# Second attention: row maxima two units ahead instead of three, and their transposes moved to the first quarter of a step

## The chip, the cores and the metric

The kernel runs on the 8 cores of one Trainium2 chip. Each core computes 256 of the 2048 tokens (two cores share one batch element) and there is no exchange between cores. The metric is the device time of the slowest core in microseconds (us), lower is better.

## The reference

Four residual blocks stand one behind the other; the change is in the third.

```python
x = x + _L0_xattn_ref(_layernorm(x), ctx, ...)      # first cross attention
x = x + _L0_ffn_ref(_layernorm(x), ...)             # routed gelu feed-forward
x = x + _L1_xattn_ref(_layernorm(x), ctx, fside, fside, Wq, Wkv, Wout, bout)
x = x + _L1_ffn_ref(_layernorm(x), weight, bias)    # ternary weights
# _L1_xattn_ref, 32 heads of width 16, 512 keys:
q = apply_axial_rope(x @ Wq); k, v = split(ctx @ Wkv); k = apply_axial_rope(k)
logits = einsum('bqhd,bkhd->bhqk', q, k) / sqrt(16)
w = softmax(logits, axis=-1)
attn = einsum('bhqk,bkhd->bqhd', w, v);  return attn @ Wout + bout
```

## The kernel before

The kernel is written engine by engine; each engine runs its own list and waits on semaphores. TensorE (PE), VectorE (DVE), ScalarE (ACT) and GpSimd (POOL) work in the order written, and SyncE (SP) issues DMAs. The eight PSUM banks are handed round by a table (`psum_plan`), which goes through the list of events once and gives each event a bank and its turn in it: an event writes a bank only when all earlier users of that bank have been read (`wait_bank`).

The second attention works in 16 **units**, u = 0 to 15: two blocks of 128 tokens times 8 groups of 4 heads. What is done for a unit, by the names of the events:

- **S(u)**: PE transposes the unit's queries, which POOL staged in `qstg`, into bank 5; ACT copies them out as two stacks (`qst`, L782 and L783). On PE it is L577.
- **M(u,0..3)**: the scores of one head, 128 queries by 512 keys, in one matmul (L585), only to find their row maxima. DVE reduces each to a negated maximum (`nmx`, L1019). The M of all units in the steady part share banks 6 and 7 in turn.
- POOL splits the four maxima in a high and a low part (`split_maxima`, `nms`, L1162 and L1164) once all four are there.
- **R(u)**: PE transposes `nms` (L591) into bank 5, the same bank as S. ACT copies it out (`mrow`, L802), and SP issues two small DMAs that put it as extra rows into `qst` (L369), so that the scores come out with the maximum already subtracted.
- **QK(u,0..3)**: the scores again, transposed, 128 keys at a time for 4 heads (L607), into banks 0 and 1 in turn. ACT takes the exponential (`wt`, L809), so QK number n waits for the exponential of QK number n-2. QK(u,0) also waits for the DMAs of its rows.
- **AV(u)**: the product with the values (L618), then ACT's `ots` (L814), **O(u)** (L623) transposes it back and DVE divides. **T** (L636) transposes two units' outputs for the output product, **OP** (three matmuls, L382) is a quarter of that product. TW, TA, TS, OA, LM, LN, X3T, X4T, FF and QP are pieces of neighbouring work.

`attention_step(u)` sets the order of all engines in step u: it does QK of unit u, AV of unit u-1, O of unit u-2, and M of unit u+LEAD with S of unit u+LEAD+1. A part M(v,3) stands behind AV, next to last in a step, and QK(u,3) follows. `START` is what comes ahead of step 0. OP stands at the end of steps 4, 6, 8 and 10, then of 13 and 14. `POOL` goes through the units in its own order: `split_maxima(u)`, some rotation of queries, `query_stage(u + 4)`, and other pieces of work.

Of the kernel before, what the change touches and what calls it, by code (L numbers as in the profile page):

```python
# [24 lines left out]
B, S, D = 4, 512, 512  # L25
# [6 lines left out]
T = N // P  # L32
CT = S // P
KF = D // P
# [10 lines left out]
QUADS = H // 4  # L45
# [3 lines left out]
WT_RING = 2 * CT  # L49
STAGE_RING = 4  # L50
SCORE_BANKS = 2
LEAD = 3
WARM_UP = 10
KEEP_UP = 6
ATT_DVE = 3
# [9 lines left out]

def maxima_chunk(u):

    return [[("M", u, 0)], [("M", u, 1)], [("S", u + 1, 0), ("M", u, 2)], [("M", u, 3), ("R", u - 1, 0)]]


def attention_step(u):


    m = maxima_chunk(u + LEAD)
    order = m[0] + [("QK", u, 0)] + m[1] + [("QK", u, 1)] + m[2] + [("O", u - 2, 0), ("QK", u, 2)] + FILL_MID.get(u, [])
    order += [("AV", u - 1, 0)]
    order += m[3][:1] + [("T", i, k) for i in range(T) for k in range(KF) if u == QUADS * i + 2 * k + 3]
    order += m[3][1:] + [("QK", u, 3)] + FILL.get(u, [])
    if u + LEAD >= UNITS:
        order = [("QK", u, 0), ("QK", u, 1), ("O", u - 2, 0)] + FILL_MID.get(u, []) + [("AV", u - 1, 0)] + m[3][1:]  # L80
        order += [("T", i, k) for i in range(T) for k in range(KF) if u == QUADS * i + 2 * k + 3]
        order += [("QK", u, 2), ("QK", u, 3)] + FILL.get(u, [])
    return [e for e in order if e[0] in FILL_KINDS or 0 <= e[1] < UNITS]
# [4 lines left out]
FILL_MID = {3 + n: [("TW", 0, n)] for n in range(2 * KF)}  # L88
FILL_MID.update({13: [("OA", 0, 0)], 14: [("LN", 3, 0)], 15: [("X4R", 0, 0)]})
FILL = {1: [("TS", 0, 0)], 4: [("OP", 0, 0)], 6: [("OP", 0, 1)], 8: [("OP", 0, 2)], 10: [("OP", 0, 3)],  # L90
        13: [("LM", 0, 0), ("OP", 1, 0)], 14: [("X4T", 0, 0), ("OP", 1, 1)]}

START = [("LV", 2, 1), ("S", 0, 0), ("KC", 6, 0), ("M", 0, 0), ("S", 1, 0), ("KC", 7, 0), ("TA", 0, 0), ("M", 0, 1), ("LN", 2, 1),
         ("M", 0, 2), ("M", 0, 3)]
START += [("M", 1, 0), ("M", 1, 1), ("X3T", 1, 0), ("S", 2, 0), ("TA", 0, 1), ("M", 1, 2), ("R", 0, 0), ("TA", 0, 2), ("M", 1, 3),
          ("QP", 1, 0), ("X3R", 1, 0)]
START += [("M", 2, 0), ("S", 3, 0), ("TA", 0, 3), ("QP", 1, 1), ("M", 2, 1), ("M", 2, 2), ("R", 1, 0), ("M", 2, 3), ("QP", 1, 2),
          ("AZ", 0, 0)]
STEPS = [e for u in range(UNITS) for e in attention_step(u)]
STEPS += [("O", UNITS - 2, 0), ("AV", UNITS - 1, 0), ("O", UNITS - 1, 0), ("OP", 1, 2), ("T", 1, 3), ("OP", 1, 3), ("OA", 1, 0), ("LM", 1, 0), ("LN", 3, 1),  # L100
          ("FF", 0, 0), ("FF", 0, 1), ("HOT", 0, 0), ("X4T", 1, 0), ("X4R", 1, 0), ("FF", 1, 0), ("FF", 1, 1)]
# [3 lines left out]
def psum_plan():  # L105
# [12 lines left out]
    order += [("X3T", 0, 0), ("QP", 0, 1), ("KT", 2 * QUADS - 2, 3), ("KT", 2 * QUADS - 1, 1)]  # L118
    start = iter((2, 0, 6, 7) * LEAD)
    maxima = 0  # L120
    for kind, u, n in ATTENTION:
        if kind == "M":
            order.append((kind, (u, n), next(start) if u < LEAD else 6 + maxima % 2))
            maxima += 1
# [1147 lines left out]
```

## Time and profile before

| | us |
|---|---|
| median of 3 runs | 198.36 |
| lowest, highest | 197.77, 208.46 |
| the profiled execution | 198.06 |
| span of its slowest core (the one profiled) | 196.2 |
| spans of the 8 cores | 192.1 to 196.2 |
| PE busy in the span | 88% |
| DVE, ACT, POOL busy | 67%, 61%, 54% |

The span is the time from the first to the last instruction of a core; 1.9 us lie around it. The second attention's steps run from about 119 to 184 us of the span. Each kernel line named here is one of the kernel before.

### The profile page before, as it was taken

To read this page: it belongs to the slowest core of one execution; us is meant where nothing else is said; L and a number is where in the kernel's file an instruction comes from. 1 tells how busy PE (TensorE), PEld (TensorE's weight loads), DVE (VectorE), ACT (ScalarE), POOL (GpSimd) and SP (SyncE) were. 2 spreads that over 40 slices of the span, in tenths; PEclk is the share of its full clock that TensorE was granted. 3 is DMA by queue.
4 is the path that set the end of the run, shared out by engine and by line. 5 is a ranking of instruction groups with operands and counts; after the bars stand their busy time and mean duration, and the time that the engine had idled before them with its cause. 6 is when DMAs were issued, how large, how long until landed. Compare 5 with 4: busy or idle time off the path is not lost.

```text
span 196.2 us, 3854 instructions; the slowest of 8 cores (192.1 to 196.2 us)
## 1 busy us (share of the span) xinstructions
PE 172.5 (88%) x1386; PEld 141.3 (72%) x1386; DVE 131.8 (67%) x232; ACT 120.5 (61%) x241; POOL 106.7 (54%) x183
## 2 busy tenths in 40 slices
PE   7499769989999705999999878999999999999684
PEld 6178568869989605899877666878887878768463
DVE  1497975779599728741242988789898898753263
ACT  4127377156997504456832888989888798788310
POOL 3071794199999999253062977666765830013030
PEclk9958969999998865799999999999999999999999
DMA  6999500196653200042014300000000000000002
GB/s 118 297 272 345 214 2 3 37 346 261 217 197 124 107 2 0 3 127 87 0 23 194 107 1 1 4 1 5 3 4 3 6 1 4 1 6 4 0 10 97
DMA packets 4210, 15.85 MB, mean 81 GB/s; under 512 B 480, under 2 KB 1248, under 8 KB 2784
## 3 DMA queue, kind: packets, MB, share of 16 engines
q1 hardware_dynamic: 4192, 15.62, 23.9%
q8 instruction: 11, 0.18, 0.4%
q14 instruction: 7, 0.06, 0.1%
HBM read 15.02 MB, written 0.52 MB: 79 GB/s over the span
## 4 chain that ended last, share of the span: by engine, by line
PE 74%; issue 7%; DVE 7%; ACT 6%; DMA 4%; SPq 1%; POOL 1%; ACTq 0%; DVEq 0%; POOLq 0%
PE banks L382 37%; PE banks L585 8%; PE banks L607 8%; PE banks L618 8%; DMA ct<-in_ctx 4%; PE banks L432 2%; PE banks L500 2%; DVE xn L883 2%; DVE nmax L900 1%; PE banks L591 1%; PE banks L441 1%; ACT wt L809 1%; ACT kst L749 1%; PE banks L623 1%; PE banks L577 1%
## 5 line engine op out<-in xcount | busy, mean ns | idle before, releaser
L1019 DVE TENSOR_REDUCE nmx<-banks 128x1 f32<-128x512 f32 x64 | 42.3, 687 | 9.4 <-PE banks L585 8.3
L809 ACT ACTIVATE wt<-banks 128x512 f32<-128x512 f32 x64 | 35.8, 590 | 3.6 <-PE banks L607 2.1
L607 PE MATMUL banks<-qst,kst 128*128 128x256 f32 x128 | 27.9, 306 | 0.5 <-ACT wt L809 0.5
L585 PE MATMUL banks<-kst,qst 128*128 128x512 f32 x64 | 28.0, 449 | 0.3 <-DVE nmx L1019 0.2
L607 PEld LDWEIGHTS banks<-qst,kst 128*128 128x128 f32 x128 | 20.3, 189 | 5.4 <-ACT wt L809 2.8
L1076 POOL TENSOR_TENSOR rstd<-veps,small_sb 128x1 f32<-128x1 f32 x8 | 4.4, 552 | 27.2 <-DVE veps L875 27.2
L382 PE MATMUL banks<-x2h,w1h 128*128 128x256 f32 x64 | 18.7, 291 | 0.1
L382 PE MATMUL banks<-x2h,w1l 128*128 128x256 f32 x64 | 18.4, 288 | 0.0
L382 PE MATMUL banks<-x2l,w1h 128*128 128x256 f32 x64 | 18.4, 288 | 0.0
L618 PE MATMUL banks<-wt,va 128*17 128x128 f32 x512 | 17.1, 274 | 0.4 <-ACT wt L809 0.4
L749 ACT ACTIVATE kst<-banks 128x512 fp32r<-128x512 f32 x16 | 8.7, 598 | 11.8 <-PE banks L500 11.7
L1102 POOL TENSOR_TENSOR rbuf<-kr,sind 128x256 f32<-128x256 f32 x8 | 15.1, 1913 | 0.4
L585 PEld LDWEIGHTS banks<-kst,qst 128*128 128x128 f32 x64 | 11.9, 187 | 4.8 <-issue 2.8
L1162 POOL TENSOR_SCALAR nms<-nmx 128x4 fp32r<-128x4 f32 x16 | 3.2, 198 | 22.1 <-DVE nmx L1019 22.1
L618 PEld LDWEIGHTS banks<-wt,va 128*17 128x17 f32 x512 | 12.6, 97 | 2.7 <-issue 1.1
L500 PE MATMUL banks<-ident_r,kstg 128*128 128x128 f32 x64 | 6.7, 255 | 8.5 <-issue 8.5
L382 PE MATMUL banks<-w2h,gh 128*128 128x512 f32 x32 | 13.7, 427 | 0.1
L382 PE MATMUL banks<-w2l,gh 128*128 128x512 f32 x32 | 13.2, 413 | 0.0
L382 PE MATMUL banks<-w2h,gl 128*128 128x512 f32 x32 | 13.2, 412 | 0.0
L382 PEld LDWEIGHTS banks<-x2h,w1h 128*128 128x128 f32 x64 | 12.7, 198 | 0.5 <-issue 0.5
L500 PEld LDWEIGHTS banks<-ident_r,kstg 128*128 128x128 f32 x64 | 6.4, 145 | 9.2 <-issue 8.7
L1117 POOL TENSOR_SCALAR kstg<-kr 128x256 fp32r<-128x256 f32 x8 | 4.9, 609 | 15.0 <-PE banks L500 15.0
(182 smaller groups left out, 454.6 us busy)
## 6 DMA issues: line engine op xcount, KB each, us to landing
w1r<-in_w SPq DMA_DIRECT2D x4, 1024.0 KB, 13.7
w2r<-in_w SPq DMA_DIRECT2D x4, 1024.0 KB, 8.2
wkv<-in_wkv SPq DMA_DIRECT2D x2, 512.0 KB, 8.9
w1r<-in_l_wq SPq DMA_DIRECT2D x1, 1024.0 KB, 4.8
w2r<-in_l_wout SPq DMA_DIRECT2D x1, 1024.0 KB, 5.0
w2r<-in_l_wt SPq DMA_DIRECT2D x1, 1024.0 KB, 5.2
ct<-in_ctx SPq DMA_DIRECT2D x2, 256.0 KB, 4.8
x<-in_x SPq DMA_DIRECT2D x1, 512.0 KB, 8.3
```

Of the source, the lines that this page charges most:

```text
L382: mm = pe.matmul(dst, a_, b_, start=(first and n == 0), stop=(last and n == len(terms) - 1))
L432: tr = pe.transpose(dst[:, cols(k)], xn[:, i, cols(k)], ident)
L500: tr = pe.transpose(dst[:, cols(i)].bitcast(F32R), kstg[:, q % 2, i, 2 * pr:2 * pr + 2, :].rearrange("p h r -> p (h r)"), ident_r[:])
L585: pe.matmul(wait_bank(pe, "M", (u, n)), qst[:, u % RING, n // 2, n % 2, :], kst[:, 2 * q + n // 2, :], start=True, stop=True).then_inc(fil ...
L607: mm = pe.matmul(bank[number % SCORE_BANKS][:, pr * 2 * P:(pr + 1) * 2 * P], kst[:, 2 * q + pr, cols(n)], qst[:, u % RING, pr].rearrange(" ...
L618: mm = pe.matmul(bank[4][32 * h:32 * h + HD + 1, cols(u % 4)], va[:, k, 4 * q + h, :], wt[:, (CT * u + k) % WT_RING, cols(h)], start=(k == ...
L749: act.activation(kst[:, n, :], group(act, "KT", n), ACT.Copy).then_inc(emptied("KT", n), 1)
L809: act.activation(wt[:, number % WT_RING, :], bank[number % SCORE_BANKS], ACT.Exp, scale=float(HD) ** -0.5).then_inc(exp_done, 1)
L1019: dve.tensor_reduce(nmx[:, u, n:n + 1], group(dve, "M", (u, n)), AX.X, ALU.max, negate=True).then_inc(emptied("M", (u, n)), 1)
L1076: pool.tensor_tensor(rstd[:, n, i:i + 1], veps[:, n, i:i + 1], minus_half, ALU.pow).then_inc(ln_rstd, 1)
L1102: last = pool.tensor_tensor(r2[:, :, :, e], z2[:, :, :, 1 - e], sind[:, i, :, e].unsqueeze(1).to_broadcast([P, H, 2 * HALF]), ALU.mult)
L1117: pool.tensor_scalar(sv[:, :, :, 1, :], src, 1.0, 0.0, ALU.mult, ALU.add)
```

## The change

LEAD goes from 3 to 2. So step u computes M of unit u+2 and S of unit u+3, and M(2,0..3), S(3) and R(1) leave START; the first bank sequence (2, 0, 6, 7) serves two units instead of three. R(u+LEAD-1), which was R(u+2) behind M(u+3,3) and ahead of QK(u,3), becomes R(u+1), behind M(u+2,1) and ahead of QK(u,1). Steps without M are 14 and 15 instead of 13 to 15.

```diff
-LEAD = 3
+LEAD = 2
 def maxima_chunk(u):
-    return [[("M", u, 0)], [("M", u, 1)], [("S", u + 1, 0), ("M", u, 2)], [("M", u, 3), ("R", u - 1, 0)]]
+    return [[("M", u, 0)], [("M", u, 1), ("R", u - 1, 0)], [("S", u + 1, 0), ("M", u, 2)], [("M", u, 3)]]
...
     order += [("AV", u - 1, 0)]
-    order += m[3][:1] + [("T", i, k) for i in range(T) for k in range(KF) if u == QUADS * i + 2 * k + 3]
-    order += m[3][1:] + [("QK", u, 3)] + FILL.get(u, [])
+    order += m[3] + [("T", i, k) for i in range(T) for k in range(KF) if u == QUADS * i + 2 * k + 3]
+    order += [("QK", u, 3)] + FILL.get(u, [])
     if u + LEAD >= UNITS:
-        order = [("QK", u, 0), ("QK", u, 1), ("O", u - 2, 0)] + FILL_MID.get(u, []) + [("AV", u - 1, 0)] + m[3][1:]
+        order = [("QK", u, 0)] + m[1][1:] + [("QK", u, 1), ("O", u - 2, 0)] + FILL_MID.get(u, []) + [("AV", u - 1, 0)]
...
-          ("QP", 1, 0), ("X3R", 1, 0)]
-START += [("M", 2, 0), ("S", 3, 0), ("TA", 0, 3), ("QP", 1, 1), ("M", 2, 1), ("M", 2, 2), ("R", 1, 0), ("M", 2, 3), ("QP", 1, 2),
-          ("AZ", 0, 0)]
+          ("QP", 1, 0), ("X3R", 1, 0), ("TA", 0, 3), ("QP", 1, 1), ("QP", 1, 2), ("AZ", 0, 0)]
```

The order on PE before, from M(5,3) of step 2 to AV(2) of step 3 (`kst,qst` is M, `qst,kst` is QK, `nms` is R, `qstg` is S, `ots` is O, `wt,va` is AV):

```order
445 L585 MATMUL banks<-kst,qst 128x512
446 L591 MATMUL banks<-ident_r,nms 128x128 x2
447 L607 MATMUL banks<-qst,kst 128x256 x2
448 L585 MATMUL banks<-kst,qst 128x512
449 L607 MATMUL banks<-qst,kst 128x256 x2
450 L585 MATMUL banks<-kst,qst 128x512
451 L607 MATMUL banks<-qst,kst 128x256 x2
452 L577 MATMUL banks<-ident_r,qstg 128x128 x2
453 L585 MATMUL banks<-kst,qst 128x512
454 L623 MATMUL banks<-small_sb,ots 128x128
455 L607 MATMUL banks<-qst,kst 128x256 x2
456 L618 MATMUL banks<-wt,va 17x128 x16
```

The same place on PE after the change, from M(4,3) of step 2 to AV(2) of step 3:

```order
441 L583 MATMUL banks<-kst,qst 128x512
442 L605 MATMUL banks<-qst,kst 128x256 x2
443 L583 MATMUL banks<-kst,qst 128x512
444 L605 MATMUL banks<-qst,kst 128x256 x2
445 L583 MATMUL banks<-kst,qst 128x512
446 L589 MATMUL banks<-ident_r,nms 128x128 x2
447 L605 MATMUL banks<-qst,kst 128x256 x2
448 L575 MATMUL banks<-ident_r,qstg 128x128 x2
449 L583 MATMUL banks<-kst,qst 128x512
450 L621 MATMUL banks<-small_sb,ots 128x128
451 L605 MATMUL banks<-qst,kst 128x256 x2
452 L616 MATMUL banks<-wt,va 17x128 x16
```

Between M(v,3) and the R that carries the same unit v there was a whole step and the M of another unit; now there are QK(u,3), M, QK and M, and R and S, the two users of bank 5, stand with only QK(u,1) between them.

On ACT before, from the copies behind AV in one step to those in the next (`wt` is the exponential of a QK, `mrow` the copy behind R, `qst` those behind S):

```order
98 L814 ACTIVATE ots<-banks 128x128
99 L820 ACTIVATE ath<-banks 128x128
100 L802 ACTIVATE mrow<-banks 4x256
101 L809 ACTIVATE wt<-banks 128x512 x3
102 L782 ACTIVATE qst<-banks 64x2x128
103 L783 ACTIVATE qst<-banks 64x2x128
104 L809 ACTIVATE wt<-banks 128x512
105 L814 ACTIVATE ots<-banks 128x128
```

and after the change, in a step of the same kind:

```order
113 L812 ACTIVATE ots<-banks 128x128
114 L818 ACTIVATE ath<-banks 128x128
115 L807 ACTIVATE wt<-banks 128x512 x2
116 L800 ACTIVATE mrow<-banks 4x256
117 L807 ACTIVATE wt<-banks 128x512
118 L780 ACTIVATE qst<-banks 64x2x128
119 L781 ACTIVATE qst<-banks 64x2x128
120 L807 ACTIVATE wt<-banks 128x512
```

The copy `mrow` moved from ahead of the exponential of QK(u-1,3) to between those of QK(u,0) and QK(u,1).

In START on PE before, from M(2,0) to QK(0,0) (`w1,x2` is QP):

```order
404 L585 MATMUL banks<-kst,qst 128x512
405 L577 MATMUL banks<-ident_r,qstg 128x128 x2
406 L382 MATMUL banks<-w1h,x2h 128x512
407 L382 MATMUL banks<-w1l,x2h 128x512
408 L382 MATMUL banks<-w1h,x2h 128x512
409 L382 MATMUL banks<-w1l,x2h 128x512
410 L585 MATMUL banks<-kst,qst 128x512 x2
411 L591 MATMUL banks<-ident_r,nms 128x128 x2
412 L585 MATMUL banks<-kst,qst 128x512
413 L382 MATMUL banks<-w1h,x2l 128x512 x4
414 L585 MATMUL banks<-kst,qst 128x512
415 L607 MATMUL banks<-qst,kst 128x256 x2
```

and after, from the second quarter of QP(1) to M(2,2) of step 0:

```order
406 L380 MATMUL banks<-w1h,x2h 128x512
407 L380 MATMUL banks<-w1l,x2h 128x512
408 L380 MATMUL banks<-w1h,x2l 128x512 x4
409 L583 MATMUL banks<-kst,qst 128x512
410 L605 MATMUL banks<-qst,kst 128x256 x2
411 L583 MATMUL banks<-kst,qst 128x512
412 L589 MATMUL banks<-ident_r,nms 128x128 x2
413 L605 MATMUL banks<-qst,kst 128x256 x2
414 L575 MATMUL banks<-ident_r,qstg 128x128 x2
415 L583 MATMUL banks<-kst,qst 128x512
```

M(2,0..3), S(3) and R(1) stand no longer among the parts of QP(1) but in step 0.

## Rows read from the trace of the kernel before

**Rows 1.** Busy time by stretch: us, PE, PEld, DVE, ACT, POOL, clock, DMA share, GB/s

```profile
72.00:75.00 3.00, 0.00 (x0) 0.00 (x0) 2.87 (x3) 0.00 (x0) 2.92 (x4) 0.50 0.00 0
112.00:118.00 6.00, 4.67 (x26) 3.78 (x27) 5.19 (x9) 5.32 (x16) 4.88 (x19) 1.00 0.00 1
136.30:140.70 4.40, 4.40 (x54) 3.61 (x53) 3.63 (x8) 3.50 (x10) 3.67 (x11) 1.00 0.01 3
```

**Rows 2.** Chain that ended last, in order of time: start, us, what (M(v,3), AV)

```profile
125.53 0.44 PE banks L585
...
129.75 0.43 PE banks L585
...
170.81 0.43 PE banks L585
...
176.53 1.00 PE banks L618 x32
...
179.91 1.00 PE banks L618 x32
```

**Rows 3.** Timeline of PE, from M(8,3) in step 5 to M in step 7: start, us

```profile
141.86 0.50 PE L585 MATMUL banks<-kst,qst 128*128 128x512 f32 x1
...
142.43 0.47 PE L607 MATMUL banks<-qst,kst 128*128 128x256 f32 x2
...
142.97 0.40 PE L607 MATMUL banks<-qst,kst 128*128 128x256 f32 x2
143.20 0.44 PE L585 MATMUL banks<-kst,qst 128*128 128x512 f32 x1
143.59 0.50 PE L607 MATMUL banks<-qst,kst 128*128 128x256 f32 x2
143.93 0.28 PE L577 MATMUL banks<-ident_r,qstg 128*128 128x128 f32 x2
...
145.79 0.50 PE L585 MATMUL banks<-kst,qst 128*128 128x512 f32 x1
146.13 0.29 PE L591 MATMUL banks<-ident_r,nms 128*128 128x128 f32 x2
...
147.47 0.40 PE L607 MATMUL banks<-qst,kst 128*128 128x256 f32 x2
147.70 0.40 PE L585 MATMUL banks<-kst,qst 128*128 128x512 f32 x1
```

**Rows 4.** Timeline of DVE and POOL behind M(8,3)

```profile
142.39 0.69 DVE L1019 TENSOR_REDUCE nmx<-banks 128x1 f32<-128x512 f32 x1 [0.34 <-PE banks L585]
...
143.27 0.20 POOL L1162 TENSOR_SCALAR nms<-nmx 128x4 fp32r<-128x4 f32 x1 [1.87 <-DVE nmx L1019]
143.55 0.20 POOL L1164 TENSOR_TENSOR nms<-nmx,nms 128x4 fp32r<-128x4 f32 x1
```

**Rows 5.** Timeline of ACT: the copy behind R and an exponential behind QK(7,0)

```profile
146.51 0.38 ACT L802 ACTIVATE mrow<-banks 4x256 f32<-4x256 f32 x1 [0.30 <-PE banks L591]
...
147.90 1.09 ACT L809 ACTIVATE wt<-banks 128x512 f32<-128x512 f32 x2 [0.54 <-PE banks L607]
```

**Rows 6.** Timeline, step 0: ACT frees bank 5, and R on PE, which waits for it

```profile
121.50 0.38 ACT L783 ACTIVATE qst<-banks 64x256 fp32r<-64x256 f32 x1
...
122.02 0.34 PE L591 MATMUL banks<-ident_r,nms 128*128 128x128 f32 x2 [0.48 <-ACT qst L783]
```

**Rows 7.** Timeline of START: M(2,0), the last quarter of QP(1), the first exponentials

```profile
115.79 0.39 PE L585 MATMUL banks<-kst,qst 128*128 128x512 f32 x1
...
118.02 1.08 PE L382 MATMUL banks<-w1h,x2l 128*128 128x512 f32 x4
...
120.16 1.08 ACT L809 ACTIVATE wt<-banks 128x512 f32<-128x512 f32 x2
```

**Rows 8.** DMAs behind the copy of rows 5: SP's issue, packets by stretch; then other DMAs, KB, us from issue to landing

```profile
146.91 1.27 SPq L369 DMA_DIRECT2D qst<-mrow  x2
...
148.90:149.00 0.10, 0.10 (x4) 0.10 (x2) 0.10 (x2) 0.10 (x2) 0.10 (x1) 1.00 0.02 5
...
out<-x SPq DMA_DIRECT2D x4, 128.0 KB, 1.8
...
small_sb<-in_small SPq DMA_DIRECT2D x1, 80.0 KB, 3.0
```

## The prediction

> **What bounds the kernel now.** I read the busy times by stretch first: in a steady step PE has work for all 4.40 us at the full clock, while DVE and ACT are busy 3.63 and 3.50 us [rows 1]. The chain that ended last agrees: between M(4,3) of step 1 and M(15,3) of step 12 it stays on PE, apart from one wait for DVE. Those eleven periods, each from the M(v,3) of one step to that of the next, take 170.81 - 125.53 = 45.28 us [rows 2]: the first is 4.22, four with an OP are about 4.4 (the stretch of [rows 1] is one), the other six about 3.93 (141.86 to 145.79, [rows 3]). The reader should then follow one unit's maximum in the timelines, since that is what the change moves. It is a chain through four engines, and today it has a whole spare step.
>
> Let t0 be the start of M(v,3) on PE. DVE starts its reduction at t0 + 0.53 and takes 0.69; POOL starts the split at t0 + 1.41 and ends its second half at 143.75, t0 + 1.89 [rows 4]. POOL and DVE were idle ahead of these, so these are latencies and not queues. Copying R out begins 0.38 behind R's start (146.13 to 146.51) and lasts 0.38 [rows 3, 5]. PE starts on bank 5 0.14 after ACT's last reader of it ends (121.88 to 122.02) [rows 6].
>
> **What the change removes.** No instruction goes: 64 M, 16 S and 16 R remain. Four M and one S and one R leave START for the steps, and steps without M are two instead of three.
>
> **R in the first quarter.** After M(v,3) PE now has QK(u,3) at t0 + 0.34, the place where R stands today [rows 3], then M(.,0), QK(.,0), M(.,1). QK(u,3) to the next QK(.,0) is 0.54 (142.43 to 142.97), so QK(.,0) stands at t0 + 0.88. M(.,1) writes the bank that M(v,3)'s reduction frees, which lets it start at t0 + 1.34 today (143.20) and holds it there after the change as well. R could then go at about t0 + 1.6. But it needs the split of the same unit v, done at t0 + 1.89; I take 0.1 for the hop from POOL to PE, between nothing and the 0.14 from ACT [rows 6]. **R starts at t0 + 2.0** and everything behind it on PE waits with it, QK(.,1) first. Today QK(.,1) starts at t0 + 1.73 (143.59).
>
> **S right behind R, in the same bank.** S is the next user of bank 5, so it waits until ACT has copied R out. The copy starts at 2.0 + 0.38 = 2.38. ACT is free by then: the exponential of QK(.,0) follows its QK by 0.43 (147.47 to 147.90) [rows 3, 5], so it is ready at 1.31, starts behind the one before at about 1.4 and ends at 2.0. The copy ends at 2.76, and **S starts at t0 + 2.90** after the hop of 0.14. Without the bank S would have gone at 2.0 + 0.18 for R (122.02 to the next PE instruction) + 0.34 for QK (143.59 to 143.93) = 2.52, so the bank adds 0.38. From S to the next M(v,3) is 1.86 (143.93 to 145.79), all PE's own work. **The period becomes 2.90 + 1.86 = 4.76.** It is a closed loop: the next R hangs on this M(v,3).
>
> **Periods with an OP.** OP delays QK(.,0) from M(v,3) by 1.68 today (145.79 to 147.47); without R's 0.12 it is 1.56, M(.,1) at 1.79 and R at 2.02, hardly held. But the exponential now starts at 1.56 + 0.43 = 1.99 and ACT takes the next instruction 0.5 after that, so the copy runs 2.50 to 2.88, S starts at 3.02, and the period is 4.88 against 4.4.
>
> **Sum of the steady part.** Seven periods without an OP and four with one: 7 x 4.76 + 4 x 4.88 = 52.84, against 45.28: **+7.6 us**. TS in the first hides in the wait.
>
> **The row DMAs.** They are moved too. From the end of the copy (146.89) to the last packet is 2.1 us (149.00) [rows 8], SP needing 1.27 for its two issues. QK(.,0) of the next step stands at 4.76 + 0.88 = 5.64, 2.88 after the copy's end. The landing of the second DMA lies between the last packet, 2.1, and 0.64 + 3.0 = 3.6, from the slowest small landing on the page (80 KB from HBM); with 1.8 of the output's DMAs it is 2.4 [rows 8]. I take 2.4, since those carry more and start from SBUF as well: hidden, with 0.4 to spare. The Trainium skill ("DMA: Bandwidth & Descriptors", Anatomy of one DMA) puts about 2.0 us of fixed cost on a DMA of GpSimd's path, mostly the receipt of the write; by it the estimate would be 2.6, hidden still.
>
> **START.** The last quarter of QP(1) moves from 118.02 to about 115.79 + 4 x 0.23 = 116.7, 1.3 earlier, and with it ACT's copy and the first exponential, from 120.16 to 118.84 [rows 7]. The copy of R(1) then ends at 119.7, S(3) goes at 119.85, M(2,3) at about 120.7, and the loop above takes over: S(4) at 123.6, M(3,3) of step 1 at 125.4 against 125.5 now [rows 2]. The gain of 1.3 is spent in two waits before step 1 ends. **-0.1**, with 0 and -1.3 as bounds. POOL's own order is unchanged, and the 3.67 us that it works in a full period [rows 1] fit in 4.76.
>
> **The end.** From M(15,3) to the start of AV(14) is 179.91 - 170.81 = 9.10 now. Then: one more period with M, 4.76; from it to AV(13) QK(13,3), OP and QK(14,0), R(15) held to 2.0, QK(14,1) and O, 2.6; AV(13) to AV(14) unchanged, 3.38 (176.53 to 179.91) [rows 2]. 10.74, so **+1.6**. No S follows R(15), so there the bank costs nothing.
>
> Total: 7.6 - 0.1 + 1.6 = +9.1 on the profiled execution's 198.06 (span 196.2 and 1.9 around it): 207.2. That execution lies 0.3 under the median of the runs, so the sum stands for the median as well, and I say **207.1 us**. Hops of 0.1 more or less in each of twelve periods, and START's bounds, make 205 to 209.
>
> **Rival 1: only one of the two waits is paid.** If S is not held by R's copy (a faster read of R, or a bank free sooner than I think), the period is 2.52 + 1.86 = 4.38, the ones with OP stay, and sum and end give 7 x 4.38 + 4 x 4.41 - 45.28 + 1.2 = +4.2: 202.3. Against it: the table gives both bank 5, and R in step 0 waited for just this today [rows 6].
>
> **Rival 2: not slower.** R fills the gap that PE has today between M(.,1) and QK(.,1), 0.39 instead of 0.23 (143.20 to 143.59), where QK waits for an exponential that now comes sooner, since `mrow` no longer stands ahead of it. Then 0.15 in seven periods goes, START gives its 1.3, and the result is -2.3: 195.8. It decides at one point: the split must be ready by t0 + 1.6 and not 1.89. DVE's 0.53 and 0.69 alone leave 0.38 for POOL, which takes 0.67 [rows 4].
>
> **Rival 3: the row DMAs land last.** It decides at 2.88 us behind the copy. At 3.6 every period would grow by 0.7 and the loop would run through the DMA: about +8 more, 215; at 3.1, +2.6, 210. For it: the landing is not in the trace. Against: 1.8 for far larger ones.
>
> **Rival 4: the clock falls.** PE would be held some 0.4 + 0.4 of 4.76 us. The granted clock was 1.00 from 112 to 118 us with PE busy 4.67 of 6.00, a thinner load than that, and 0.50 (1.2 GHz) only where PE had stood still, as at 72 to 75 [rows 1]. If it fell in the whole steady part, 1.86 of each period would double: +20, about 227. The Trainium skill ("TensorE: Matmul & The Clock Gate", A second HAM failure mode) tells of a kernel in which short idles between groups of matmuls, as PSUM banks are cycled, made the clock go up and down; by that rule this rival would be the likely one, and these rows speak against it.
>
> **Chances.** Forecast (205 to 209) 0.70, rival 1 0.09, rival 2 0.05, rival 3 0.12, rival 4 0.02, anything else 0.02. The range takes in rival 1 and the near half of rival 3: 202.2 to 210.5, leaving out some 0.15. 2% is about what a measurement of this kernel can tell from no change: 194.4 to 202.3. Faster by more 0.01; within 2%: rival 2 and half of rival 1, 0.10; slower 0.89.
>
> **What the profile after would show.** Right: PE's R waiting 0.3 to 0.4 for POOL's L1164 and PE's S waiting for ACT's `mrow`, in nearly every step; periods of 4.76 and 4.88, all alike instead of 3.9 and 4.4; ACT and POOL on the chain that ended last; QK(.,0) waiting for nothing but PE's order; the clock 1.00. Wrong: S going 0.5 behind R (rival 1), no waits at R (rival 2), QK(.,0) waiting for a DMA (rival 3). What would upset the sum most is a queue on DVE or POOL ahead of the split that today's slack hides, for every 0.1 there costs 1.2 us.

## The result and the profile after

| | before | after |
|---|---|---|
| the profiled execution, us | 198.06 | 207.48 |
| span of its slowest core | 196.2 | 205.6 |
| spans of the 8 cores | 192.1 to 196.2 | 202.1 to 205.6 |
| median of the runs | 203.41 (4 runs; 198.36 of the first 3) | 207.33 (4 runs) |
| PE busy | 88% | 85% |

The ratio of after to before is 1.0447, 95% interval 1.0417 to 1.0477: slower, by 9.4 us between the two profiled executions. The median of 203.41 cannot be set against 207.33, since two of the four runs before (208.46 and 208.78) and one of the four after (216.19, two of its cores at a granted clock of 0.83) fell in a slower state that executions of either kernel can fall in, and the ratio leaves those out.

All times below are starts in a core's trace. A bracket at the end of a line says how long the engine stood idle ahead of it and what released it.

The chain that ended last in the profile after, through one period (start, us, what). It answers to [rows 2] and, link by link, to [rows 3 to 5]:

```profile
145.13 0.44 PE banks L583
145.60 0.70 DVE nmx L1017
146.48 0.21 POOL nms L1160
146.76 0.21 POOL nms L1162
147.02 0.38 PE banks L589 x2
147.47 0.38 ACT mrow L800
147.86 0.14 issue
147.99 0.34 PE banks L575 x2
148.33 0.30 PE banks L583
148.63 0.11 PE banks L621
148.74 0.24 PE banks L605 x2
148.97 1.00 PE banks L616 x32
149.97 0.42 PE banks L583
```

Before, the chain stayed on PE; now, in a period without an OP such as this one, it leaves PE at M(v,3), goes through DVE, POOL, PE's R and ACT's copy, and comes back at S. In the four periods with an OP it leaves PE only at a QK, for its exponential, and comes back by the copy and S. The period is 149.97 - 145.13 = 4.84, and the two waits stand in the timeline at its end, which answers to [rows 3]:

```profile
147.02 0.36 PE L589 MATMUL banks<-ident_r,nms 128*128 128x128 f32 x2 [0.18 <-POOL nms L1162]
...
147.47 0.37 ACT L800 ACTIVATE mrow<-banks 4x256 f32<-4x256 f32 x1 [0.44 <-PE banks L589]
...
147.99 0.34 PE L575 MATMUL banks<-ident_r,qstg 128*128 128x128 f32 x2 [0.31 <-ACT mrow L800]
```

The list of waits from 128 us on counts them (us in total, times, longest):

```profile
PEld banks L589 <- POOL nms L1162: 3.8, 8, 0.5
...
PE banks L575 <- ACT mrow L800: 3.4, 11, 0.3
```

Eight periods wait at R, eleven at S. The busy time in a period without an OP, which answers to [rows 1] (same columns):

```profile
130.60:135.40 4.80, 4.23 (x50) 3.04 (x50) 3.21 (x7) 3.56 (x8) 2.69 (x9) 1.00 0.02 4
```

PE is busy for 4.23 of 4.80 us, where it was busy for all of the 4.40 of [rows 1]; the ends of matmuls are modelled, so this is a rough measure. The granted clock is 1.00. The rest of the chain that ended last, at M(3,3) of step 1, M(14,3) of step 12, M(15,3) of step 13 and the start of AV(14):

```profile
125.73 0.44 PE banks L583
...
179.05 0.44 PE banks L583
...
183.19 0.45 PE banks L583
...
189.23 1.00 PE banks L616 x32
```

The eleven periods take 179.05 - 125.73 = 53.32 us against 45.28 [rows 2]: +8.0. The rest up to AV(14) takes 10.18 against 9.10: +1.1. Together 9.1, and START takes 0.1 off: M(.,3) of step 1 stands 0.20 later than before, on a core on which R(0) already stood at 114.70, against 114.39 on the core profiled before. So from R(0) to AV(14) the loss is 9.0; the other 0.3 of the 9.4 is that later R(0), which the change did not make: R(0) stands at 110.35 to 114.39 on the eight cores before and at 111.33 to 114.70 after.

START itself did go faster at first:

```profile
118.34 0.30 PEld L605 LDWEIGHTS banks<-qst,kst 128*128 128x128 f32 x2 [0.45 <-DMA qst<-mrow]
...
119.14 0.59 ACT L807 ACTIVATE wt<-banks 128x512 f32<-128x512 f32 x1
...
119.61 0.36 ACT L800 ACTIVATE mrow<-banks 4x256 f32<-4x256 f32 x1
...
122.33 0.30 PEld L605 LDWEIGHTS banks<-qst,kst 128*128 128x128 f32 x2 [0.54 <-DMA qst<-mrow]
```

The first exponential is 1.0 earlier than in [rows 7], and 1.3 when each is counted from its core's R(0) (5.77 behind it before, 4.44 after). QK(0,0) and QK(1,0) now wait for the DMAs of their rows. They also give what the trace before did not show: from the end of the copy (119.97) to QK(1,0) are 2.36 us.

### The profile page after: what moved, and what is told of

Read it like the earlier page. It is cut to its first block, busy times and chain, and to the rows that moved or that the text cites. A ratio compares the mean times of both kernels' runs of the same rounds, so it can differ in the third digit from the quotient of the medians.

```text
span 205.6 us, 3853 instructions; the slowest of 8 cores (202.1 to 205.6 us)
## 1 busy us (share of the span) xinstructions
PE 175.7 (85%) x1386; PEld 141.1 (69%) x1386; DVE 131.7 (64%) x232; ACT 122.5 (60%) x241; POOL 105.1 (51%) x183
## 4 chain that ended last, share of the span: by engine, by line
PE 62%; DVE 12%; issue 9%; ACT 9%; DMA 4%; POOL 2%; SPq 1%; POOLq 0%; ACTq 0%; DVEq 0%
PE banks L380 34%; PE banks L616 8%; PE banks L583 5%; PE banks L605 4%; DVE nmx L1017 3%; DMA wqk<-in_wqk 3%; ACT mrow L800 2%; PE banks L575 2%; PE banks L498 2%; PE banks L430 2%; DVE ang L858 2%; PE banks L589 2%; DVE xn L881 2%; ACT wt L807 2%; PE banks L439 2%
## 5 line engine op out<-in xcount | busy, mean ns | idle before, releaser
L807 ACT ACTIVATE wt<-banks 128x512 f32<-128x512 f32 x64 | 36.6, 590 | 6.2 <-PE banks L605 5.6
L583 PE MATMUL banks<-kst,qst 128*128 128x512 f32 x64 | 28.5, 454 | 0.5 <-DVE nmx L1017 0.2
L605 PEld LDWEIGHTS banks<-qst,kst 128*128 128x128 f32 x128 | 20.9, 189 | 3.8 <-DMA qst<-mrow 1.0
L583 PEld LDWEIGHTS banks<-kst,qst 128*128 128x128 f32 x64 | 11.9, 187 | 5.6 <-issue 2.7
L934 DVE TENSOR_TENSOR w2l<-w2r,w2h 128x2048 fp32r<-128x2048 f32 x4 | 10.2, 2580 | 4.4 <-ACT w2h L701 4.4
```

What stands on the lines that cost most here:

```text
L583: pe.matmul(wait_bank(pe, "M", (u, n)), qst[:, u % RING, n // 2, n % 2, :], kst[:, 2 * q + n // 2, :], start=True, stop=True).then_inc(fil ...
L605: mm = pe.matmul(bank[number % SCORE_BANKS][:, pr * 2 * P:(pr + 1) * 2 * P], kst[:, 2 * q + pr, cols(n)], qst[:, u % RING, pr].rearrange(" ...
L807: act.activation(wt[:, number % WT_RING, :], bank[number % SCORE_BANKS], ACT.Exp, scale=float(HD) ** -0.5).then_inc(exp_done, 1)
L934: dve.tensor_tensor(w2l[c % SLOTS][:], w2r[c % SLOTS][:], f32(w2h[c % SLOTS][:]), ALU.subtract).then_inc(w2_los, 1)
```

## The experiments

The four of the first group cross two things: how old the unit is that R carries, and whether R shares bank 5 with S. The first of them keeps LEAD 2, the other three have LEAD 3.

The total of a run also holds where its slowest core's R(0) stands, anywhere from 110 to 116 us in these traces, whichever the kernel. So this table counts from R(0), in PE's timeline of one core each: to M(.,3) of step 1, then eleven periods, then up to AV(14). Cores of one kernel with a mean granted clock above 0.93 agree with the last column within 0.2 us.

| kernel | R(0) to step 1 | eleven periods | up to AV(14) | together |
|---|---|---|---|---|
| before | 11.1 | 45.3 | 9.1 | 65.5 |
| changed | 11.0 | 53.3 | 10.2 | 74.5 |
| changed, R in bank 2 | 10.8 | 48.4 | 10.9 | 70.1 |
| LEAD 3, R in the first quarter | 12.2 | 52.6 | 9.3 | 74.2 |
| LEAD 3, R one unit older | 12.1 | 49.9 | 9.2 | 71.1 |
| the same, R in bank 2 | 11.9 | 45.8 | 10.0 | 67.7 |
| the same, R(1) in START | 11.4 | 45.8 | 10.0 | 67.2 |
| changed, longer split | 11.1 | 55.0 | 10.5 | 76.6 |
| LEAD 2, bank 2, R behind QK(u,1) | 11.2 | 51.7 | 11.4 | 74.3 |
| before, R behind QK(u,3) | 10.8 | 44.9 | 8.9 | 64.6 |

**R in a bank of its own.** The changed kernel, but:

```diff
         elif kind in ("S", "R"):
-            order.append((kind, u, 5))
+            order.append((kind, u, 5 if kind == "S" else 2))
```

> The changed kernel with R in bank 2 (beside O and T) instead of bank 5, so that S no longer waits for the copy of R. Theory (two waits in series: R waits for POOL's split, then S waits for ACT's copy of R): S goes some 0.5 behind R, a period is 1.96 + 0.52 + 1.88 = 4.4 us with and without an OP instead of 4.85, eleven of them save 5.0, so 202.5 us (201.7 to 203.3), with PE's R still waiting for L1162 of POOL in the periods without an OP. Rival (one wait for the split explains it all, the bank is hidden behind ACT's and PE's own work): 207.3, unchanged.

Measured: 202.01 us, ratio to the kernel before 1.0158 (1.0111 to 1.0204). The timeline of one of its periods:

```profile
143.38 0.37 PE L589 MATMUL banks<-ident_r,nms 128*128 128x128 f32 x2 [0.17 <-POOL nms L1162]
143.58 0.47 PE L605 MATMUL banks<-qst,kst 128*128 128x256 f32 x2
...
143.84 0.37 ACT L800 ACTIVATE mrow<-banks 4x256 f32<-4x256 f32 x1 [0.45 <-PE banks L589]
143.89 0.28 PE L575 MATMUL banks<-ident_r,qstg 128*128 128x128 f32 x2
```

S now starts 0.51 behind R, while ACT's copy still runs, and R waits for POOL as before. The periods are all 4.40 (141.50 to 145.90 in its chain). The eleven periods give back 4.9 us, and the whole stretch 4.3 (74.5 to 70.1), since the end takes 0.8 more: there O, the other user of bank 2, comes close behind R and waits for the copy in its turn. Of the 4.6 that are left over the kernel before, 3.1 are in the eleven periods, all in those without an OP, where R waits for the split. So both waits are paid, in series.

**LEAD back at 3, R in the same place.** The kernel before, but `maxima_chunk` gives `[("M", u, 1), ("R", u - 1, 0)]` as its second part and R no longer stands ahead of QK(u,3); START is untouched.

> LEAD back at 3 and START as before; only R moves, to the first quarter, still one unit behind the M of its step (R(u+2) in step u), in bank 5. Theory (the distance from M(v,3) to R(v) and the shared bank make the loss, LEAD makes none): periods of 4.85 again, except that the last step with M has no S; 206 us (205 to 207.5). Rival (LEAD 2 itself costs, by fewer units of M ready ahead or by START): 200 or less.

Measured: 206.84 us, ratio 1.0415 (1.0366 to 1.0465). Its chain that ended last, at steps 1, 11 and 12:

```profile
127.63 0.44 PE banks L585
...
176.10 0.45 PE banks L585
...
180.23 0.44 PE banks L585
```

Ten periods of 4.85, and one of 4.13 in the step that has no S. This is the loss of the change without LEAD 2 (74.2 against 74.5 in the table): what counts is where R stands, close behind M(v,3) and close ahead of S, not the number of units of maxima ahead.

**LEAD 3, R one unit older, bank 5.** As the one before, with `("R", u - 2, 0)`, and R(1) taken out of START.

> LEAD 3, R in the first quarter but one unit older (R(u+1) in step u, its split done a step ago), in bank 5; R(1) leaves START for step 0. The wait for the split is gone, the bank is shared with S still. Theory: R at t0 + 1.65, copy of R done at 2.45, S at 2.55, period 4.4 without an OP and 4.85 with one: 203 us (202 to 204). Rival (the bank hides behind other work): 197.5 or less.

Measured: 203.90 us, ratio 1.0249 (1.0195 to 1.0304). From its timeline:

```profile
137.78 0.29 PE L591 MATMUL banks<-ident_r,nms 128*128 128x128 f32 x2
...
138.17 0.37 ACT L802 ACTIVATE mrow<-banks 4x256 f32<-4x256 f32 x1
...
138.69 0.34 PE L577 MATMUL banks<-ident_r,qstg 128*128 128x128 f32 x2 [0.31 <-ACT mrow L802]
```

R waits for nothing, S for the copy. The periods are 4.43 (136.24 to 140.67) without an OP and 4.84 (140.67 to 145.51) with one. So the bank alone costs in every period, the split only where no OP stands between.

**The same with R in bank 2.** Both edits together.

> As the one before, and R in bank 2: neither wait. Theory: R fills the gap in which QK(u,1) waits for an exponential, periods of 3.8 and 4.4, some 0.12 less than before in the seven without an OP: 197.2 us (196.3 to 198.3), a little faster than the kernel before or equal to it. Rival (R between QK(u,0) and QK(u,1) costs by its place in ACT's order, whatever it waits for): 200 or more.

Measured: 200.47 us, ratio 1.0077 (1.0047 to 1.0107): not the 197.2 of the theory, and inside the rival's 200 or more. Its periods are 3.99 (143.44 to 147.43) and 4.40 (139.04 to 143.44), nearly as before (3.93 and 4.4), but none is shorter. The timeline from M(.,1) on shows why, and its chain, then its last two O, show where the rest went:

```profile
144.65 0.50 PE L585 MATMUL banks<-kst,qst 128*128 128x512 f32 x1
...
144.99 0.29 PE L591 MATMUL banks<-ident_r,nms 128*128 128x128 f32 x2
...
145.12 0.47 PE L607 MATMUL banks<-qst,kst 128*128 128x256 f32 x2
```

```profile
121.39 0.25 ACT mrow L802
121.65 0.02 issue
121.66 0.61 SPq L369
122.28 0.04 issue
122.32 1.63 DMA qst<-mrow
```

```profile
174.81 0.30 PE L623 MATMUL banks<-small_sb,ots 128*128 128x128 f32 x1 [0.35 <-ACT mrow L802]
...
178.90 0.30 PE L623 MATMUL banks<-small_sb,ots 128*128 128x128 f32 x1 [0.60 <-ACT mrow L802]
```

M(.,1) waits for DVE to free its bank, and R fills just the gap behind it: QK(.,1) stands 0.47 behind M(.,1), where it stood 0.39 behind it before [rows 3]. R(1), now in step 0, sends its row late: QK(1,0) waits 0.68 for it. And in steps 13 and 14, which have neither M nor S between R and O, O waits for the copy of R to free bank 2; the copy stands behind an exponential in ACT's order, so here the rival's reason holds. By the table the start takes 0.8 more than before, the periods 0.5 and the end 0.9.

**R(1) kept in START.** The fourth, with R(1) back in START and left out of step 0.

> The fourth experiment (LEAD 3, R(u+1) in the first quarter, bank 2) with R(1) kept in START. There QK(1,0) waited 0.68 us for the DMA of its row, since R(1) had moved into step 0. Theory: that wait goes, 0.5 to 0.7 us less than there, ratio 1.004 (1.000 to 1.007); the rest is 0.07 in each period without an OP, 4.00 in place of 3.93. Rival: no difference to the fourth, 1.008.

Measured: ratio 0.9969 (0.9936 to 1.0003), at a granted clock near 0.82 for both kernels, so it says little of a higher one. On a core with a mean granted clock of 0.97 the periods are 4.00 (131.65 to 135.65 in the chain) and 4.40, and QK(1,0) waits 0.22, for an exponential, not for a row. The wait goes as expected, and by the table it is worth 0.5 us. What the expectation left out is the end, still 0.9 longer: the stretch takes 1.7 more than before, not 0.8.

**A longer split.** The changed kernel with `pool.tensor_scalar(spare[:], nmx[:, u], 1.0, 0.0, ALU.mult, ALU.add)` ahead of the split.

> The changed kernel with one more POOL instruction of 128x4 ahead of each split (about 0.25 us from start to start). Theory: POOL's split is a link of the loop that sets every period, those with an OP too (there R stood only just behind it), so eleven periods and the two after them grow by 0.2 to 0.28 each: 210.2 us (209.6 to 211). Rival (POOL had slack; the wait at R is set by PE and ACT): 207.4, within 0.5.

Measured: ratio 1.0405 (1.0314 to 1.0496), at a granted clock of about 0.83 on half of the cores or more. The trace of a core granted 0.97 already showed 0.16 a period, not the 0.2 to 0.28 expected, and the second expectation was written with that in hand.

> The lengthened split once more, at full clock. On an undisturbed core the run above showed periods of 5.00 instead of 4.85, which is 0.16 for the added instruction: theory 13 x 0.16 over the changed kernel, 209.5 us (208.9 to 210.2), all periods alike. Rival: 207.4.

Measured: 209.44 us in the lowest of six executions, the one with all cores at a granted clock of 0.958 or more. The chain of a core at 0.958 in another execution, a period with an OP and one without:

```profile
147.25 0.43 PE banks L584
...
152.26 0.44 PE banks L584
...
153.60 0.20 POOL spare L1161
153.80 0.17 POOL nms L1162
...
157.26 0.43 PE banks L584
```

5.01 and 5.00 against 4.85: 0.16 for each period, which is what the added instruction takes from start to start (148.60 to 148.76). POOL's split is a link of the loop. The whole stretch grows by 2.1, which is 13 times 0.16.

**LEAD 2, bank 2, R behind QK(u,1).**

> LEAD 2 and R in bank 2 as in the first experiment, but R behind QK(u,1) instead of ahead of it: by then the split is ready, so neither wait should be left, and the copy of R comes behind the exponential of QK(u,1). Theory: the row DMAs become the link that is late. The copy ends at t0 + 3.05, the rows land 2.35 later (as QK(1,0) of the changed kernel showed: 119.97 to 122.33), at 5.4, where QK of the next unit stands at 4.85 without that wait: 0.5 us in most periods; 202 us (200.5 to 203.5), with PE waiting for DMA qst. Rival (the rows are in time, and LEAD 2 with R late enough costs nothing): 197.5.

> LEAD 2, bank 2, R behind QK(u,1), once more at full clock. Theory: periods of 4.55 and 4.85 in turn, PE's QK(u,0) waiting for the row DMAs: 203.5 us (202 to 205). Rival (rows in time): 197.5.

Measured: ratio 1.0283 (1.0228 to 1.0337) the first time, at a granted clock of about 0.83 on half of the cores or more; then 205.08 us in one execution at 0.95 and more, just above the range, with periods of 4.53 (133.40 to 137.93) and 4.88 (137.93 to 142.81). The periods came out as forecast and the reason did not. From the timeline:

```profile
140.78 0.36 ACT L800 ACTIVATE mrow<-banks 4x256 f32<-4x256 f32 x1
...
141.28 0.30 PE L621 MATMUL banks<-small_sb,ots 128*128 128x128 f32 x1 [0.44 <-ACT mrow L800]
...
143.65 0.40 PE L605 MATMUL banks<-qst,kst 128*128 128x256 f32 x2
```

It is O, the next user of bank 2, that waits for the copy of R, 0.44 us, and QK of the next unit comes 2.51 us behind the copy's end and does not wait. Row DMAs hold PE only in steps 0 to 2 (0.9, 1.5 and 0.6 us). So the theory of late rows falls for the steady part and holds for its start. From R(0) to AV(14) this kernel takes as long as the changed one (74.3 against 74.5) and 4.2 longer than with R ahead of QK(u,1): its 205.08 lies lower than 207.33 because its slowest core's R(0) stood at 112.66 and not at 114.70.

**The kernel before, R behind QK(u,3).**

```diff
-    order += m[3][1:] + [("QK", u, 3)] + FILL.get(u, [])
+    order += [("QK", u, 3)] + m[3][1:] + FILL.get(u, [])
```

> The kernel before (LEAD 3, bank 5) with R behind QK(u,3) instead of ahead of it, so ACT takes the exponential of QK(u,3) ahead of the copy of R. Theory (QK(u,1) waits in the kernel before because the copy of R stands ahead of that exponential): the exponential ends 0.28 earlier, up to 0.15 us goes from each of the seven periods without an OP: 197.4 us, ratio 0.995 (0.990 to 1.000). Rival (ACT's order only moves the wait on): 1.000 or above.

> The kernel before with R behind QK(u,3), taken once more: in the run above the granted clock was some 0.8 on all cores, so its periods say nothing of the kernel at full clock. Theory as above: periods without an OP shorter than 3.93, ratio 0.995 (0.990 to 1.000). Rival: 1.000 or above.

Measured: 0.9966 (0.9939 to 0.9992) the first time, at a granted clock near 0.82, and 0.9972 (0.9945 to 0.9998) at a granted clock of about 0.95, where the profiled execution took 198.00: some 0.6 us below the kernel before, the only version whose interval stays below 1, if barely. The table bears it out: 64.6 against 65.5. The timeline of step 5:

```profile
143.10 0.60 ACT L809 ACTIVATE wt<-banks 128x512 f32<-128x512 f32 x1
...
143.59 0.35 ACT L802 ACTIVATE mrow<-banks 4x256 f32<-4x256 f32 x1
...
143.83 0.42 PE L607 MATMUL banks<-qst,kst 128*128 128x256 f32 x2
```

QK(.,1) stands 1.62 behind M(.,3) (142.21) instead of 1.73 [rows 3], and the periods without an OP are 3.86 instead of 3.93. Half of the 0.15 that was expected at most.

## Why the prediction was right or wrong

**The bound and the mechanism held.** The prediction said that the change closes a loop from M(v,3) over DVE, POOL, R, ACT's copy and S back to M, and that both waits are paid. The trace has the loop as its chain, and the experiments took its links away one by one: of the 9.0 us between R(0) and AV(14) a bank apart gave back 4.3, an older unit some 3 (at LEAD 3, from 74.2) and both 6.5; 0.16 us put into the split came back as 0.16 in the period.

**R at t0 + 2.0, S at t0 + 2.90, period 4.76:** R came at t0 + 1.96 (145.06 to 147.02) and S at 2.93, and the period is 4.85. The step that missed is "From S to the next M(v,3) is 1.86", a term mis-sized: S starts from a wait now, its two transposes take 0.34 instead of 0.28, and M follows 1.91 behind it. The copy behind R too takes 0.45 to start instead of 0.38, for the same reason; the hop of 0.1 that was assumed from POOL was 0.06. I had taken both latencies from rows in which PE came to the instruction without having stood still. Seven times 0.09, less four times the 0.03 that the periods with an OP were put too high, are the 0.5 us by which 52.84 fell short of 53.32.

**Periods with an OP, 4.88:** measured 4.85, by the way that was named (exponential, copy, S). That the longer split lengthens these as well shows that R is no more than just ahead: in one of them R stands at 142.19 and the copy at 142.64, 0.45 behind it, as in the periods where R is the last link.

**The end, +1.6:** measured +1.1. The step that failed is "one more period with M, 4.76": the period from step 12 to 13 is 4.14 (179.05 to 183.19), since S(u+3) does not exist for u = 13 and M has only the wait for the split. I had noted that for R(15) and not for R(14). The experiment with LEAD 3 has the same short period, 4.13.

**START, -0.1:** held, and by its steps. Counted from R(0), the first exponential came 1.3 earlier, as forecast. S(3), S(4) and M(.,3) of step 1 stand at 120.12, 123.86 and 125.73, where 119.85, 123.6 and 125.4 were forecast, for a core whose R(0) stood 0.31 earlier. Not named were the waits of QK(0,0) and QK(1,0) for their rows, and these times show no cost of theirs.

**The row DMAs** took 2.36 us to be seen by PE, where 2.4 was taken; the 2.88 of slack hid them in every steady step. The Trainium skill ("DMA: Bandwidth & Descriptors", Anatomy of one DMA) states about 2.0 us of fixed cost for a DMA of GpSimd's path. With SP's 0.64 for the issue ahead of it the estimate by that figure is 2.6, somewhat above the 2.36 of the trace. Rival 3 was not so far off: it decided three steps of one experiment.

**Rival 1** was the experiment with bank 2: 202.3 forecast, 202.0 measured, with periods of 4.38 and 4.41 forecast and 4.40 measured. That the totals agree so well is luck in part: from R(0) to AV(14) +4.2 was forecast and +4.6 measured, the end being longer, and the slowest core's R(0) stood at 113.07, earlier than 114.39. **Rival 2** fell: with the split a unit old and a bank of its own, R does not make the kernel faster there, since M(.,1) is held by DVE and R comes behind it. Where the gap of 0.39 could be had was the other end, ACT's order, and it was worth 0.07 a period. **Rival 4:** PE waited in every period, 0.2 to 0.5 us at a time, and the granted clock stayed at 1.00 from 120 to 190 us. The Trainium skill ("TensorE: Matmul & The Clock Gate", A second HAM failure mode) tells of a kernel in which short idles between groups of matmuls, as PSUM banks are cycled, made the clock go up and down. The trace here does not show that.

**The total:** 207.2 by the sum against 207.48 for the profiled execution, and 1.044 against 1.0447 for the ratio. That it came so close is luck: the periods were put 0.5 us too low and the end 0.6 too high, which leaves the forecast +9.1 beside the 9.0 measured from R(0) to AV(14), and the 0.3 of the later R(0) came from outside the sum. A last step missed: "the sum stands for the median as well" took 198.36 for the kernel before, and its four runs have a median of 203.41. Between the two medians lie 3.9 us, where 8.7 was forecast.

## What to carry to other kernels

When the order on an engine is written out by hand, follow one datum through all engines and add the latencies: a stage that comes back to the same engine within one period makes a loop, and the loop, not the busiest engine, sets the period. Moving an instruction also moves it next to other users of its bank: here a bank apart gave back 4.3 us and an older datum some 3, and in bank 2 the same wait came back with another neighbour, O. A step that starts from a wait costs a little more than the same step in a stream, so take latencies from rows that waited. A forecast period that comes true is no proof of its reason: read which wait stands there. And compare a stretch between two fixed instructions, since a run's total also holds what happened ahead of it: here up to 4 us between cores that run the same kernel (R(0) at 110.35 to 114.39).

## What the runs showed of the hardware

A PE pair of transposes takes 0.34 to 0.37 us when it starts from a wait and 0.28 or 0.29 in a stream (ends of matmuls are modelled), and its reader on ACT starts 0.45 behind it (147.02 to 147.47) instead of 0.38 (146.13 to 146.51). In a chain, PE starts 0.14 behind the end of ACT's copy and 0.06 behind the end of POOL's split (146.96 to 147.02). A row DMA of 2 KB from SBUF to SBUF, the second of two issued by SP one behind the other, is seen by PE 2.3 to 2.4 us after the copy that feeds it (119.97 to 122.33; in another kernel 1.63 us behind the end of its issue, 122.32 to 123.95). An added POOL instruction of 128x4 elements costs 0.16 us in a chain, though its row says 0.20.
